# Joining residual, bias and gate to each expert's row inside the expert loop of an attention and mixture-of-experts block

## The chip, the cores and the metric

The kernel runs on one core of a Trainium2 chip. Times are microseconds (us) of one execution on the device. TensorE (PE in the profile) multiplies, VectorE (DVE), ScalarE (ACT) and GpSimd (POOL) work elementwise, SyncE (SP) issues most of the DMA transfers. A name with a q behind it (ACTq) is the instruction queue of that engine, with its register, wait and branch instructions.

## The reference

8 sequences of 512 tokens, model width 128. First comes linear attention with Fourier features and a layer norm over x plus its result, then a mixture of 8 experts of which each token takes the 2 with the largest logits, and a second layer norm:

```python
x = layernorm(x + attention(x))                       # 16 heads of 8, cos and sin features
logits = x @ Wr + br
route_w = softmax(logits); mask = the two largest
routed = route_w * mask / sum(route_w * mask)
h = relu(x @ W1[e] + b1[e])                           # 128 -> 512, for each chosen expert e
expert_out = h @ W2[e] + b2[e]                        # 512 -> 128
x = layernorm(x + sum_e routed[e] * expert_out[e])
```

With two experts kept, the weight of the first is the sigmoid of the gap between its logit and the second's, and that of the second is the sigmoid of minus the gap.

## The kernel before, in words

**Attention stage.** It goes over the sequences one after the other (`body`, 16 steps `u` each), its instructions interleaved by hand on all engines. Rows of x lie in on-chip memory with token t*128+p on partition p (`x_rows`). For each sequence the normalised rows go to `rows_s`, with two more columns (the number of the first expert, the row's place in the output); GpSimd scatters them to `routed_dram`, sorted by expert (L1293). ScalarE's `keep_rows` copies them to `x_all` for the last stage, and GpSimd keeps the two largest logits in `best`.

**Expert loop.** The sorted rows make 72 tiles of 128 rows, each of one expert. The loop (`tile_steps`) runs over groups of 8 tiles: the first and the last group are written out with fixed numbers, the seven between them are a loop whose waits and addresses are worked out in registers. A tile passes through these steps, on these engines and lines:

- SyncE loads the tile's rows to `xg` (L402), up to eight tiles ahead.
- TensorE transposes it (L687), VectorE takes that to `xgT` (L1134).
- ScalarE copies the expert's weights and biases, 1156 columns, to one of four slots `w_now` (`weights`, L835). It waits until VectorE has taken the output of the tile four places earlier (semaphore `y_e`), which used the slot before. At the start of a group it first reads the eight expert numbers of the group into registers (`entries`, L292).
- TensorE runs the first layer (L696), VectorE the relu (L1142), TensorE the second layer (L705), one tile later than the first: its order is first layer of tile k, second layer of k-1, transpose of k+2.
- VectorE adds b2 and takes the result to `y_row` (`output`, L1171, raises `y_e`). It also works out for each tile the rows' places, by four small instructions (`target_1` to `target_3`, L1152 to L1166).
- GpSimd scatters `y_row` to `expert_dram` (L1311): it waits for `y_e` and for the places, in this order.

Each engine takes its instructions in the order of its program.

**Last stage.** Two gates for all tokens are worked out before the loop (L1118 to L1122, with an exponential on ScalarE, L826). For each sequence SyncE loads the two experts' rows (L421, pieces of 512 bytes, four sequences ahead), ScalarE scales the first (L852), GpSimd adds x (L1335), VectorE adds the second times its gate (L1200, four instructions), then statistics (L1206, L1210), the power on GpSimd (L1320 to L1329), the norm on ScalarE (L862) and the store (L425). `y_sum` has two places, so VectorE's sum for sequence n waits for the norm of n-2 (`fin_ok`).

Of the kernel before, what the change touches and what calls it, by code (L numbers as in the profile page):

```python
# [27 lines left out]
P = 128  # L28
# [17 lines left out]
N_WLOADS = 11  # L46
# [11 lines left out]
XW = P + 2  # L58
N_TILES = 72
UNROLL = 8  # L60
Y_RING = 4
RING_X = UNROLL

# [17 lines left out]
def build(nc, x, proj, Wq, bq, Wk, bk, Wv, bv, Wo, bo, W1, b1, W2, b2, Wr, br,  # L81
# [4 lines left out]
    x_rows = x.rearrange("b (t p) d -> b p t d", p=P)  # L86
    out_rows = out.rearrange("b (t p) d -> b p t d", p=P)

    ctx = ExitStack()
    with ctx:  # L90
# [48 lines left out]
        best = sb("best", [P, TILES, TOPK])  # L139
# [36 lines left out]
        def take(n):  # L176
# [4 lines left out]
        xg = take(RING_X * XW).rearrange("p (r n) -> p r n", r=RING_X)  # L181
        xgT = take(2 * P).rearrange("p (r n) -> p r n", r=2)
# [3 lines left out]
        spare = take(UNROLL).rearrange("p (r n) -> p r n", r=UNROLL)  # L186
        y_at = take(UNROLL).rearrange("p (r n) -> p r n", r=UNROLL).bitcast(U32)
        ended = take(N_TILES * EXP).rearrange("p (i e) -> p i e", i=N_TILES)
        tiles_f = take(4 * EXP).rearrange("p (k e) -> p k e", k=4)
# [3 lines left out]
        gate = take(4 * TILES).rearrange("p (k t) -> p k t", k=4)  # L193
        y_back = take(Y_RING * TOPK * LEN).rearrange("p (r k t d) -> p r k t d", r=Y_RING, k=TOPK, t=LT)
# [28 lines left out]
            "y_ok", "bo_ok", "ln_stat", "ln_aggr", "ln_eps", "ln_pow", "ln_shift", "xn_ok", "x_kept", "xr_mm", "xr_ev",  # L223
# [4 lines left out]
            "w1_in", "b1_mm", "b1_ok", "b2_mm", "b2_ok", "gap_ok", "gap_exp", "gates_ok",  # L228

            "xT_t", "xT_e", "h_t", "h_e", "y_t", "y_e", "w_ok", "pick1", "pick2", "y_at_ok",  # L230

            "first_ok", "sum1", "sum2", "fin_stat", "fin_aggr", "fin_eps", "fin_rstd", "fin_mean", "fin_shift",
# [9 lines left out]
        y_in_sem = [sem(f"y_in{r}") for r in range(Y_RING)]  # L242
# [31 lines left out]

        def gate_of(k, n, t):

            return gate[:, 2 + k, n * LT + t:n * LT + t + 1]
# [39 lines left out]
        def _(sp):  # L317
# [50 lines left out]
            sp.dma_start(rows_s[:, :, P:XW], c_tok).then_inc(s["wload"], 16)  # L368
# [28 lines left out]
            def load_tile(i, r, row):  # L397
                if not isinstance(i, int):

                    hold(sp, "xT_t", UNROLL, i, r + 1 - RING_X)  # L400
                    hold(sp, "y_at_ok", UNROLL, i, r + 1 - RING_X)
                sp.dma_start(xg[:, r, :], routed_dram[bass.ds(row, P), :]).then_inc(x_in_sem[r], 16)  # L402
# [10 lines left out]
            back = expert_dram[0:TOPK * ROWS, :].rearrange("(k b t p) d -> b k p t d", k=TOPK, t=LT, p=P)  # L413

            for n in range(BATCH + Y_RING):
                if n < BATCH:
                    if n >= Y_RING:

                        sp.wait_ge(s["sum2"], n - Y_RING + 1)
                    for k in range(TOPK):  # L420
                        sp.dma_start(y_back[:, n % Y_RING, k, :, :], back[n, k]).then_inc(y_in_sem[n % Y_RING], 16)  # L421
                if n >= Y_RING:
                    m = n - Y_RING
                    sp.wait_ge(s["fin_ok"], m + 1)
                    sp.dma_start(out_rows[m], y_fin[:, m % 2, :, :]).then_inc(fin_sem[m % 2], 16)  # L425
# [302 lines left out]
        def _(act):  # L728
# [43 lines left out]
            def keep_rows(b):  # L772
                wait(act, "xn_ok", 1, b, 1)
                xb = x_all[:, b * LT:(b + 1) * LT, :] if isinstance(b, int) else x_all[:, bass.ds(b * LT, LT), :]
                act.activation(xb, rows_s[:, :, 0:P], ACT.Copy).then_inc(s["x_kept"], 1)


# [12 lines left out]
            def body(b, ph):  # L790
                first = isinstance(b, int) and b == 0
                last = isinstance(b, int) and b == BATCH - 1
                for u in range(UNITS):
# [8 lines left out]
                    if u == 10 and not first:  # L802
                        keep_rows(b - 1)
# [581 lines left out]
```

## Time and profile before

| what | value |
|---|---|
| median of three runs | 574.71 us (570.42 to 575.21) |
| the profiled execution, its own time | 576.13 us |
| its span, first to last instruction | 574.2 us |
| busy in the span: PE, DVE, ACT, POOL | 85%, 75%, 69%, 69% |
| mean granted TensorE clock | 0.923 |

The rows further down are of the profiled execution, which took 1.42 us more than the median. Its time has 1.9 us outside the span. Three stretches follow each other: attention to 390 us, the expert loop to 535 us, the last stage to the end.

### The profile page before, as it was taken

Reading aid. Unit: us, or ns where it says so; the run is one execution under the profiler, and the core shown is the slowest. Engines: PE = TensorE matmul, PEld = TensorE weight load, DVE = VectorE, ACT = ScalarE, POOL = GpSimd, SP = SyncE. Lnnn points to the kernel's source line nnn. Section 1 sums busy time; section 2 is a strip of 40 time slices with the busy share of each in tenths; the row PEclk is TensorE's granted clock in tenths of the full one; section 3 lists DMA queues with packets and bytes.
Section 4 is the critical chain, followed back from the end, with each engine's and each line's share of the span. In section 5 each row is a group of like instructions: output and inputs, shape, how many; then the busy total and the mean of one; then the engine's idle time right before and its main releaser. Section 6 shows DMA issues by size and latency. Waiting matters only on the chain.

```text
span 574.2 us, 14081 instructions
## 1 busy us (share of the span) xinstructions
PE 487.1 (85%) x4206; PEld 309.4 (54%) x4206; DVE 432.5 (75%) x1106; ACT 397.5 (69%) x489; POOL 393.9 (69%) x400
## 2 busy tenths in 40 slices
PE   5698799999998999999999898976999999999000
PEld 2443344444444444444444442766999999999000
DVE  5678968989988778978979886154777777777273
ACT  2497698898797798797898796205656565664284
POOL 2179689899899589789898967171454544545394
PEclk9699999999999999999999999556999999999555
DMA  4685305315216215216126035122222222221662
GB/s 111 159 191 163 102 29 152 99 32 165 83 51 172 58 33 163 84 48 164 48 78 162 25 111 158 63 66 65 73 66 69 69 74 70 71 71 42 186 191 73
DMA packets 59224, 55.78 MB, mean 97 GB/s; under 512 B 8759, under 2 KB 51369, under 8 KB 59177
## 3 DMA queue, kind: packets, MB, share of 16 engines
q1 hardware_dynamic: 53921, 45.80, 29.3%
q0 software_dynamic: 4352, 8.99, 4.8%
q8 instruction: 30, 0.49, 0.4%
q10 hardware_dynamic: 904, 0.36, 0.2%
q14 instruction: 17, 0.14, 0.1%
HBM read 37.16 MB, written 17.97 MB: 96 GB/s over the span
## 4 chain that ended last, share of the span: by engine, by line
PE 47%; POOL 23%; issue 11%; DVE 7%; ACT 5%; DMA 3%; SPq 0%; ACTq 0%; POOLq 0%; DVEq 0%
PE ang L696 12%; PE misc L705 11%; POOL feats L1224 5%; POOL routed_dram L1293 5%; PE misc L551 4%; PE ang L496 4%; PE misc L516 4%; POOL qk_f L309 3%; DVE turns L938 2%; DVE feats L946 2%; PE ang L487 2%; POOL parts L311 2%; PE ang L483 2%; POOL parts L313 2%; PE ang L687 1%
## 5 line engine op out<-in xcount | busy, mean ns | idle before, releaser
L938 DVE TENSOR_SCALAR turns<-ang 128x1024 f16<-128x1024 f32 x128 | 155.4, 1217 | 43.3 <-PE ang L487 27.0
L756 ACT ACTIVATE feats<-ang 128x1024 f32<-128x1024 f32 x128 | 131.9, 1031 | 58.9 <-PE ang L496 56.8
L1224 POOL TENSOR_TENSOR feats<-feats 128x1024 f32<-128x1024 f32 x56 | 108.9, 1947 | 45.1 <-ACT feats L757 44.8
L757 ACT ACTIVATE feats<-ang 128x1024 f32<-128x1024 f32 x128 | 132.0, 1031 | 0.0
L1311 POOL DMA_INDIRECT expert_dram<-feats x72 | 68.7, 955 | 76.3 <-DVE feats L1166 73.9
L835 ACT ACTIVATE feats<-weights_mem 128x1156 f32 x72 | 82.9, 1165 | 54.4 <-DVE feats L1171 42.4
L946 DVE TENSOR_TENSOR feats<-feats 128x1024 f32<-128x1024 f32 x72 | 102.1, 1418 | 0.7 <-ACT feats L757 0.6
L1293 POOL DMA_INDIRECT routed_dram<-rows_s,slots x64 | 80.6, 1259 | 18.9 <-issue 18.3
L496 PE MATMUL ang<-turns,negi 128*128 128x512 f16 x256 | 77.5, 384 | 5.4 <-DVE turns L938 4.6
L696 PE MATMUL ang<-feats 128*128 128x128 f32 x576 | 78.0, 279 | 0.0
L705 PE MATMUL misc<-feats 128*128 128x128 f32 x576 | 76.3, 276 | 0.0
L696 PEld LDWEIGHTS ang<-feats 128*128 128x128 f32 x576 | 71.6, 196 | 0.2 <-DVE feats L1134 0.2
L551 PE MATMUL misc<-feats,kv_pad 128*32 128x512 f32 x512 | 67.5, 602 | 4.6 <-POOL feats L1224 2.0
L705 PEld LDWEIGHTS misc<-feats 128*128 128x128 f32 x576 | 70.5, 193 | 0.1
L516 PE MATMUL misc<-feats,v_pad 128*32 128x256 f32 x1024 | 68.5, 385 | 1.6 <-POOL feats L1224 1.6
L1142 DVE TENSOR_TENSOR feats<-ang,feats 128x512 f32<-128x512 f32 x72 | 49.8, 691 | 21.7 <-PE ang L696 21.4
L483 PEld LDWEIGHTS ang<-proj_stk,weights_mem 72*128 72x128 bf16 x512 | 32.1, 101 | 39.8 <-issue 37.9
L516 PEld LDWEIGHTS misc<-feats,v_pad 128*32 128x32 f32 x1024 | 26.8, 109 | 39.7 <-issue 27.9
L483 PE MATMUL ang<-proj_stk,weights_mem 72*128 72x128 bf16 x512 | 40.9, 225 | 6.6 <-DMA weights_mem<-parts_dram 3.9
L487 PE MATMUL ang<-weights_mem,proj_stk 72*128 72x512 bf16 x128 | 38.4, 381 | 0.0
L496 PEld LDWEIGHTS ang<-turns,negi 128*128 128x128 f16 x256 | 21.4, 98 | 25.9 <-DVE turns L938 12.1
L1171 DVE TENSOR_TENSOR feats<-misc,feats 128x128 f32<-128x128 f32 x72 | 20.9, 290 | 9.9 <-PE misc L705 1.0
(155 smaller groups left out, 605.1 us busy)
## 6 DMA issues: line engine op xcount, KB each, us to landing
weights_mem<-parts_dram SPq DMA_DIRECT2D x192, 96.0 KB
parts_dram<-parts SPq DMA_DIRECT2D x16, 384.0 KB, 3.1
feats<-routed_dram SPq DMA_DIRECT2D x72, 65.0 KB, 1.8
feats<-expert_dram SPq DMA_DIRECT2D x16, 256.0 KB, 3.7
x_all<-attn_x SPq DMA_DIRECT2D x8, 256.0 KB, 5.3
weights_mem<-ffn_W SPq DMA_DIRECT2D x8, 256.0 KB, 3.3
out<-feats SPq DMA_DIRECT2D x8, 256.0 KB, 2.4
x_in<-attn_x SPq DMA_DIRECT2D x7, 256.0 KB, 3.1
```

What stands on the lines that cost most here:

```text
L483: mm = pe.matmul(a[:, at:at + FEAT], stk[:, 0, hg, g, tok:tok + P], proj_stk[:, :], start=(g == 0), stop=False, skip_group_check=True)
L496: mm = pe.matmul(ang[:, slot(ph, u), t * 512:(t + 1) * 512], negi[:, :], turns[:, u % 2, t * 512:(t + 1) * 512], start=False, stop=True, s ...
L516: mm = pe.matmul(misc[32 * g:32 * g + 32, 0, 0:2 * FEAT].rearrange("p (a m) -> p a m", a=2), v_pad[:, 2 * half + t, g, hg * PADH:(hg + 1) ...
L551: mm = pe.matmul(misc[32 * g:32 * g + 32, 1, :], kv_pad[:, a, g, hg * PADH:(hg + 1) * PADH], feats[:, 2 * hg + g // 2, a, (g % 2) * LEN:(g ...
L696: mm = pe.matmul(h_bank[r % 2][:, j * P:(j + 1) * P], w_now[:, r % W_RING, j * P:(j + 1) * P], xgT[:, r % 2, :], start=True, stop=True)
L705: mm = pe.matmul(y_bank[r % 2][:, 0:P], hidT[:, r % 2, j * P:(j + 1) * P], w_now[:, r % W_RING, AT_W2 + j * P:AT_W2 + (j + 1) * P], start= ...
L756: act.activation(f[:, 0, :], a, ACT.Sin, scale=TWO_PI)
L757: act.activation(f[:, 1, :], a, ACT.Sin, scale=TWO_PI / 2).then_inc(s["sines"], 1)
L938: dve.tensor_scalar(turns[:, u % 2, :], ang[:, slot(ph, u), :], MAGIC, -MAGIC, ALU.add, ALU.add)\
L946: dve.tensor_tensor(f, f, f, ALU.mult).then_inc(s["sq_v"], 1)
L1224: pool.tensor_tensor(f, f, f, ALU.mult).then_inc(s["sq_p"], 1)
L1293: pool.indirect_dma_start(routed_dram, bass.IndirectOffsetOnAxis(slots[:, k, t:t + 1], 0), rows_s[:, t, :], None).then_inc(s["scattered"], 16)
```

## The change

- x is read and the result written with token 4p+t on partition p, so that each partition's piece is 2048 bytes instead of 512; so are the experts' rows in the last stage. The constant places of the tokens are loaded in four transfers for that.
- A routed row has a third extra column, the gap of its two largest logits. `best`, `keep_rows` and the gates before the loop are gone.
- In the loop, GpSimd adds x and b2 for each tile (`add_input`), ScalarE scales the sum by the gate (`scale_input`), and `output` multiplies the second layer's result by the gate and adds the sum. As the two gates of a token add up to one, x is then in the sum of its two rows.
- The places are worked out for four tiles at once (`targets`), with the signed half gap; ScalarE makes four tiles' gates by one sigmoid (`gates`).
- The last stage adds two rows and normalises. Its 16 loads are all issued at once, into places of their own.

```diff
-        x_rows = x.rearrange("b (t p) d -> b p t d", p=P)
+        x_rows = x.rearrange("b (p t) d -> b p t d", t=LT)
...
@@ ScalarE, expert loop @@
+            def gates(i, q):
+                at = slice(q * QUAD, (q + 1) * QUAD)
+                wait(act, "gap_ok", TOPK, i, q + 1)
+                wait(act, "y_e", UNROLL, i, (q - 1) * QUAD)
+                act.activation(gate[:, at, :], gap[:, at, :], ACT.Sigmoid, scale=2.0).then_inc(s["gate_ok"], 1)
+                wait(act, "gate_ok", TOPK, i, q + 1)
+            def scale_input(i, r):
+                if r % QUAD == 0:
+                    gates(i, r // QUAD)
+                wait(act, "xb_ok", UNROLL, i, r + 1)
+                x_b = xb[:, r % W_RING, :]
+                act.activation(x_b, x_b, ACT.Copy, scale=gate[:, r, :]).then_inc(s["xbg_ok"], 1)
             def steps(i, head, tail):
                 if not tail:
                     x_e = entries(mybir.EngineType.Activation, tab_e, i, EXP - 1)
-                    for r in range(UNROLL):
+                for r in range(UNROLL):
+                    if not tail:
                         weights(i, r, x_e[r])
+                    if not (head and r < 1) and not (tail and r > 0):
+                        scale_input(*back(i, r, 1))
...
@@ VectorE, expert loop @@
+            def targets(i, q):
+                at = slice(q * QUAD, (q + 1) * QUAD)
...
+                for r in range(q * QUAD, (q + 1) * QUAD):
+                    wait(dve, x_in_sem[r], 16, i, 16)
+                    wait(dve, y_sem[r], 16, i, 0)
...
             def output(i, r):
                 wait(dve, "y_t", UNROLL, i, r + 1)
-                dve.tensor_tensor(y_row[:, r, :], y_bank[r % 2][:, 0:P], w_now[:, r % W_RING, AT_B2:AT_B1], ALU.add)\
+                wait(dve, "xbg_ok", UNROLL, i, r + 1)
+                wait(dve, y_sem[r], 16, i, 0)
+                dve.scalar_tensor_tensor(out=y_row[:, r, :], in0=y_bank[r % 2][:, 0:P], scalar=gate[:, r, :],
+                                         in1=xb[:, r % W_RING, :], op0=ALU.mult, op1=ALU.add)\
                     .then_inc(s["y_e"], 1)
...
+            targets(0, 0)
             x_evac_tile(0, 0)
...
@@ VectorE, last stage @@
-                dve.wait_ge(s["sum1"], n + 1)
+                dve.wait_ge(y_in_sem[n], 32)
...
-                for t in range(LT):
-                    ins = dve.scalar_tensor_tensor(out=y_sum[:, r, t, :], in0=y_back[:, n % Y_RING, 1, t, :],
-                                                   scalar=gate_of(1, n, t), in1=y_back[:, n % Y_RING, 0, t, :],
-                                                   op0=ALU.mult, op1=ALU.add)
+                dve.tensor_tensor(y_sum[:, r, :, :], y_back[:, n, 0, :, :], y_back[:, n, 1, :, :], ALU.add)\
...
@@ GpSimd, expert loop @@
+            def add_input(i, r):
+                wait(pool, x_in_sem[r % RING_X], 16, i, 16)
+                wait(pool, "w_ok", UNROLL, i, r + 1)
+                wait(pool, "y_e", UNROLL, i, r + 1 - W_RING)
+                pool.tensor_tensor(xb[:, r % W_RING, :], xg[:, r % RING_X, 0:P], w_now[:, r % W_RING, AT_B2:AT_B1],
+                                   ALU.add).then_inc(s["xb_ok"], 1)
             def steps(i, head, tail):
                 for r in range(UNROLL):
+                    if not tail:
+                        add_input(i, r)
                     if not (head and r < 1) and not (tail and r > 0):
                         j, q = back(i, r, 1)
                         hold(pool, "y_e", UNROLL, j, q + 1)
-                        hold(pool, "y_at_ok", UNROLL, j, q + 1)
+                        hold(pool, "y_at_ok", TOPK, j, q // QUAD + 1)
```

## Rows read from the trace of the kernel before

**Rows 1.** Stretch, length, then busy PE, PEld, DVE, ACT, POOL, PEclk, DMA share, GB/s:

```profile
396.00:532.00 136.00, 135.75 (x1210) 135.48 (x1209) 104.73 (x498) 78.61 (x68) 67.52 (x71) 1.00 0.24 66
```

**Rows 2.** Timeline of the expert loop: start, length, engine, line, tiles, idle before:

```profile
409.52 0.29 DVE L1171 TENSOR_TENSOR feats<-misc,feats 128x128 f32<-128x128 f32 x1
...
410.08 0.95 POOL L1311 DMA_INDIRECT expert_dram<-feats  x1 [0.95 <-DVE feats L1171]
...
411.21 0.97 PEld L696 LDWEIGHTS ang<-feats 128*128 128x128 f32 x8
...
411.41 0.29 DVE L1171 TENSOR_TENSOR feats<-misc,feats 128x128 f32<-128x128 f32 x1
...
411.83 1.17 ACT L835 ACTIVATE feats<-weights_mem 128x1156 f32 x1 [0.45 <-DVE feats L1171]
...
412.42 0.69 DVE L1142 TENSOR_TENSOR feats<-ang,feats 128x512 f32<-128x512 f32 x1 [0.31 <-PE ang L696]
412.59 0.96 POOL L1311 DMA_INDIRECT expert_dram<-feats  x1 [1.55 <-DVE feats L1166]
...
415.01 0.97 PEld L696 LDWEIGHTS ang<-feats 128*128 128x128 f32 x8
```

**Rows 3.** ScalarE alone in the loop, over the seam of two groups of eight:

```profile
419.41 1.17 ACT L835 ACTIVATE feats<-weights_mem 128x1156 f32 x1 [0.73 <-DVE feats L1171]
422.39 2.23 ACT L835 ACTIVATE feats<-weights_mem 128x1156 f32 x2 [1.81 <-issue]
```

**Rows 4.** ScalarE's table read in the loop (min/median/max ns):

```profile
L292 ACTq TENSOR_LOAD <-feats x3: 546/554/555, 404.4 to 435.0; - x3
```

**Rows 5.** ScalarE in the attention stage, and its loop-end instruction:

```profile
187.78 1.02 ACT L756 ACTIVATE feats<-ang 128x1024 f32<-128x1024 f32 x1 [2.90 <-PE ang L496]
...
L298 ACTq ALU_OP  x2: 35/35/35, 187.8 to 313.7; - x2
```

**Rows 6.** Single lines: a scaled copy, two GpSimd sums; two scatters back to back:

```profile
L852 ACT ACTIVATE feats<-feats x32: 384/386/402, 538.9 to 561.3; 128x128 f32<-128x128 f32 x32
...
L1335 POOL TENSOR_TENSOR feats<-feats,x_all x8: 1254/1262/1267, 540.3 to 561.8; 128x512 f32<-128x512 f32 x8
...
L1267 POOL TENSOR_TENSOR hot<-iota,pick_no x16: 239/241/1283, 91.5 to 374.8; 128x32 f32<-128x32 f32 x16
...
350.83 0.96 POOL L1293 DMA_INDIRECT routed_dram<-rows_s,slots  x1 [0.30 <-issue]
```

**Rows 7.** Timeline at the start of the loop:

```profile
390.10 4.01 SPq L402 DMA_DIRECT2D feats<-routed_dram  x8
...
392.65 0.29 DVE L1134 COPY feats<-ang 128x128 f32<-128x128 f32 x1 [2.47 <-PE ang L687]
...
395.72 0.15 DVE L1160 SCALAR_TENSOR_TENSOR feats<-feats 128x1 f32<-128x1 f32 x1
```

**Rows 8.** Timeline of the last stage:

```profile
538.87 1.28 ACT L852 ACTIVATE feats<-feats 128x128 f32<-128x128 f32 x4 [12.13 <-DMA feats<-expert_dram]
...
541.59 1.14 DVE L1200 SCALAR_TENSOR_TENSOR feats<-feats 128x128 f32<-128x128 f32 x4 [9.51 <-POOL feats L1335]
...
544.42 1.14 DVE L1200 SCALAR_TENSOR_TENSOR feats<-feats 128x128 f32<-128x128 f32 x4 [0.38 <-POOL feats L1335]
...
557.34 1.14 DVE L1200 SCALAR_TENSOR_TENSOR feats<-feats 128x128 f32<-128x128 f32 x4 [0.56 <-ACT feats L862]
...
563.61 1.14 DVE L1200 SCALAR_TENSOR_TENSOR feats<-feats 128x128 f32<-128x128 f32 x4 [0.56 <-ACT feats L862]
```

**Rows 9.** As rows 1, the last stage and a load of weights:

```profile
537.00:539.00 2.00, 0.00 (x0) 0.00 (x0) 0.00 (x0) 0.13 (x1) 0.00 (x0) 0.50 1.09 309
...
358.00:360.00 2.00, 1.62 (x12) 1.27 (x11) 1.43 (x5) 0.28 (x2) 1.70 (x2) 0.95 1.06 405
```

**Rows 10.** As rows 1, around two thin stretches of TensorE:

```profile
185.70:189.10 3.40, 2.04 (x16) 0.71 (x17) 1.74 (x2) 1.32 (x2) 2.57 (x3) 1.00 0.48 134
...
356.40:359.80 3.40, 2.22 (x18) 1.73 (x15) 1.23 (x4) 0.97 (x3) 2.64 (x3) 1.00 1.01 343
```

More of the change, by code:

```diff
@@ L45 @@
 KV_STEP = [4, 5, 6, 7, 8, 9, 10, 11]
[L46 removed]
+N_WLOADS = 14
 N_SETUP = 8
@@ L241, in build @@
         fin_sem = [sem(f"stored{r}") for r in range(2)]
-        y_in_sem = [sem(f"y_in{r}") for r in range(Y_RING)]
+        y_in_sem = [sem(f"y_in{r}") for r in range(BATCH)]
         block = ctx.enter_context(nc.Block())
@@ L366, in _ @@
                 sp.dma_start(dst, src).then_inc(s["wload"], 16)
-            sp.dma_start(rows_s[:, :, P:XW], c_tok).then_inc(s["wload"], 16)
+            own = c_tok.rearrange("(q t) s c -> s q t c", t=LT)
+            for q in range(LT):
+                sp.dma_start(rows_s[q * P // LT:(q + 1) * P // LT, :, P:P + 2], own[q]).then_inc(s["wload"], 16)
             sp.dma_start(b1_raw[:, :], b1.rearrange("e (j p) -> (e j) p", p=P)).then_inc(s["wload"], 16)
@@ L412, in _ @@
                 sp.wait_ge(y_sem[r], 16 * N_TILES // UNROLL)
[L413 to L425, printed above, removed]
+            back = expert_dram[0:TOPK * ROWS, :].rearrange("(k b p t) d -> b k p t d", k=TOPK, t=LT, p=P)
+            for n in range(BATCH):
+                for k in range(TOPK):
+                    sp.dma_start(y_back[:, n, k, :, :], back[n, k]).then_inc(y_in_sem[n], 16)
+            for n in range(BATCH):
+                sp.wait_ge(s["fin_ok"], n + 1)
+                sp.dma_start(out_rows[n], y_fin[:, n % 2, :, :]).then_inc(fin_sem[n % 2], 16)
             for r in range(2):
@@ L1158, in target_2 @@
[L1158 to L1161 removed]
+            def targets(i, q):
+                at = slice(q * QUAD, (q + 1) * QUAD)
+                now = 2 * QUAD * i + q * QUAD
+                cols = (lambda v: v[:, now:now + QUAD].unsqueeze(2)) if isinstance(now, int) \
+                    else (lambda v: v[:, bass.ds(now, QUAD)].unsqueeze(2))
+                for r in range(q * QUAD, (q + 1) * QUAD):
+                    wait(dve, x_in_sem[r], 16, i, 16)
+                    wait(dve, y_sem[r], 16, i, 0)
+                dve.tensor_tensor(first_pick[:, at, :], xg[:, at, P:P + 1], cols(e_w), ALU.is_equal)
+                dve.scalar_tensor_tensor(out=spare[:, at, :], in0=xg[:, at, P:P + 1], scalar=0.0, in1=cols(spare_f),
+                                         op0=ALU.is_lt, op1=ALU.mult).then_inc(s["pick1"], 1)
+                wait(dve, "pick1", TOPK, i, q + 1)
+                dve.scalar_tensor_tensor(out=gap[:, at, :], in0=first_pick[:, at, :], scalar=-0.5,
+                                         in1=xg[:, at, P + 2:XW], op0=ALU.add, op1=ALU.mult).then_inc(s["gap_ok"], 1)
+                wait(dve, "gap_ok", TOPK, i, q + 1)
+                dve.scalar_tensor_tensor(out=first_pick[:, at, :], in0=first_pick[:, at, :], scalar=-float(ROWS),
+                                         in1=xg[:, at, P + 1:P + 2], op0=ALU.mult, op1=ALU.add)\
@@ L1182, in steps @@
                     if not tail:
-                        target_3(i, r)
+                        if r == AHEAD:
+                            targets(i, 1)
+                        if r == AHEAD + QUAD and not (isinstance(i, int) and i == N_TILES // UNROLL - 1):
+                            targets(i + 1, 0)
                         if not (r >= UNROLL - 2 and isinstance(i, int) and i == N_TILES // UNROLL - 1):
                             x_evac_tile(*((i, r + 2) if r < UNROLL - 2 else (i + 1, r + 2 - UNROLL)))
+            targets(0, 0)
             x_evac_tile(0, 0)
```

103 lines of the change are left out of this document (25 added, 78 removed).

## The prediction

> **What bounds the kernel now.** I read the page first (its table of slices and its chain), then the stretches, and then the timeline of the stage that the change rewrites. In the expert loop TensorE is busy for 135.75 of 136.00 us [rows 1]: nothing else is waited for, and a tile costs what its two layers and one transpose cost, 1.90 us (two first layers two tiles apart: 415.01 - 411.21 = 3.80) [rows 2]. What matters there is how much room each of the other engines has before TensorE would wait for it. The reader should follow one slot of weights. VectorE has the output of tile k-4 at 411.41 + 0.29 = 411.70. ScalarE starts the copy for tile k at 411.83, 0.13 later, and has it 1.17 later, 1.30 after the output. TensorE wants it at 415.01, 3.31 after the output [rows 2]. So the weights have 2.0 us to spare, and that room is what pays for the seam between two groups, where ScalarE reads the eight expert numbers: from one copy's start to the next it takes 422.39 - 419.41 = 2.98 us there [rows 3], and TensorE notices nothing. In the last stage TensorE is idle and the end is set by a chain of small steps through VectorE, GpSimd and ScalarE: every second sequence starts 563.61 - 557.34 = 6.27 us after the one before it in the same place [rows 8].
>
> **Expert loop: a chain in place of the room.** The change puts one link after the other between the output of tile k-4 and the weights of tile k. ScalarE's order is now weights k-1, scale k-2, weights k; scale k-2 waits for GpSimd's sum k-2; and this sum stands in GpSimd's queue behind the send of tile k-4, which waits for the output of k-4. Link by link, from the end of that output:
> - Send starts: 0.89 (412.59 - 411.70, where waits are worked out in registers). In the two groups that are written out it is 0.27 (410.08 - 409.81) [rows 2].
> - Send: 0.95 [rows 2].
> - From send to sum: no row shows a sum right behind a send. Two sends are 0.30 apart [rows 6]; the gap lies between 0 and 0.30, and I take 0.15.
> - Sum of 128x128: rows have 128x512 at 1.26 and 128x32 at 0.24 [rows 6]. A line through them gives 0.45; the lower bound is 0.24, the upper 0.60, since single ones of the small kind took longer beside other work, up to 1.28.
> - Scale: 0.06 for the semaphore (an estimate, half of the 0.13 above), then 0.32 until the next copy can start (four take 1.28) [rows 8]; 0.39 alone [rows 6].
> - Copy of the weights 1.17, and 0.05 until TensorE has seen it.
>
> Sum: 0.89 + 0.95 + 0.15 + 0.45 + 0.06 + 0.32 + 1.17 + 0.05 = 4.04, where 3.31 is allowed. The weights are 0.73 late. From the start of a first layer to the output of the tile before it are 2.39 us (411.21 to 413.60, one tile after 411.70) [rows 2]; so the loop closes over three tiles, in 4.04 + 2.39 = 6.43 us instead of 5.70. Every third tile is late by 0.73.
>
> **The seam.** ScalarE's table read stands behind scale k-2 now, which waits; before, it stood behind a copy of weights that had nothing but the old output to wait for. Two things show that it can't start under the wait. In the attention stage ScalarE sat idle for 2.90 us before the sine of L756 at 187.78, and the loop-end instruction that stands behind it, which waits for nothing, ran at 187.8, with the sine and not 2.9 us before it [rows 5]. In the loop the table read of 0.55 us first runs at 404.4, right behind a copy's start [rows 4]. The Trainium skill, "Perfetto Trace Analysis", section "DVE / Act Engine Instruction", speaks against this: it lets an instruction that waits stand in a wait queue while the sequencer goes on to the next. By that rule the read would hide under the wait; the row on L298 doesn't bear it out, and its time is the first rival below. With the read in the chain, 2.98 stands where 0.32 stood: 4.04 - 0.32 + 2.98 = 6.70, and 6.70 + 2.39 = 9.09 for three tiles, 3.39 more than now.
>
> Following the tiles through a group: the seam tile is late by 3.39 against the tile three before it, then one more third tile by 0.73, then the next seam. A group of eight takes some 15.2 + 4.1 = 19.3 us. Over the loop: seven seams at 3.39 = 23.7; the seam behind the first written-out group, where the send starts 0.62 earlier, 2.8; seven inner lags at 0.73 = 5.1; in the written-out groups 0.11 at four places = 0.4. Together 32.0 us more.
>
> **What hides in the loop.** The four small instructions of VectorE for each tile become five for each four tiles. They come in one lump, about 0.7 us (five of 0.15 [rows 7]), but relu and output have 0.31 us of idle time a tile [rows 2] and the small ones are gone from the other tiles; and TensorE now waits longer than that for weights. Cost 0; if TensorE did not wait, at most 0.4 a lump, 18 lumps, 7 us. The new waits of `targets` for loads and sends are for things two tiles old. `output` gains a wait for the scaled sum: the links above have it 2.50 + 0.39 = 2.89 behind the output of two tiles before, and the output's own turn comes at 2 x 1.90 - 0.29 = 3.51, so it is there 0.6 us early; queued behind it on VectorE is the evacuation of a transpose. The sigmoid of four gates (0.3 us with its own wait) falls where ScalarE waits for the sum: 0. Of tables, ScalarE's copies and identities follow the sine now without a load, and I expect the same behind a sigmoid.
>
> **Start of the loop: +1.6.** VectorE does `targets(0, 0)` before the first evacuation, which is at 392.65 now. It waits for four loads instead of one; loads go out 0.5 us apart (eight in 4.01) [rows 7], so 1.5 later, less what the first transpose took, plus five small instructions: 1.6. Bounds 0.7 (the small ones alone) and 2.2.
>
> **Last stage: -5.7.** The first sum need not wait for scaling and x: it starts with the load at 538.9 and not at 541.59, -2.7 [rows 8]. In the chain of 6.27, four scalings of 1.14 become one sum of 128x512; nearest row L1142, 0.69 [rows 2], so -0.45; one of GpSimd's four steps in a row goes beside the others, -0.1 (an estimate: the wait between two of its steps). That leaves 5.72. From the first to the last of the eight sums it takes 563.61 - 541.59 = 22.0 us now. Then the second follows the first 2.4 later (now 544.42 - 541.59 = 2.83, less 0.45), and three rounds of 5.72 follow: 19.6, so -2.4. Behind the last sum 0.55 of the same chain is saved once more. Together 2.7 + 2.4 + 0.55 = 5.7. Pieces of 2048 bytes instead of 512: the 4 MB of loads move at some 309 GB/s now, and weights in pieces of 2048 bytes moved at 405 [rows 9], so 10 us instead of 14. All 16 loads stand before the first store: at 405 it just clears, at 309 the third norm waits some 3 us for it. Bounds -3 and -7.
>
> **Attention stage: 0.** ScalarE loses eight copies of 128x512; a copy is no more than L1142's 0.69 [rows 2], so at most 5.5 in all, but in the chain of waits the steps behind them are TensorE's, without a gap. The three more small loads and the larger pieces of x lie beside work. Bounds -2 and 0.
>
> **Sum.** 32.0 + 1.6 - 5.7 = +27.9 on the profiled execution: 576.13 + 27.9 = 604.0. That execution was 1.42 over the median of the runs, so 602.6. With GpSimd's sum at 0.24 and no gap, each of the eight seams and seven inner lags is 0.36 less, and the loop takes 27 us more instead of 32; with 0.60 and 0.30 each is 0.30 more, and it takes 37 more.
>
> **Rivals.**
> - The table read runs under the wait (the rule above). Then only the third tiles lag: 56 tiles of the loop are 18.7 such steps at 0.73, 13.6, and 0.4 outside: 576.13 + 14.0 + 1.6 - 5.7 - 1.4 = 584.6. Against it: [rows 5].
> - Not slower: the links fit into the 3.31. This decides at one place, where the send starts. If it starts 0.27 behind the output, as in the written-out groups [rows 2], gap and sum may take 0.49 together before the weights are late (3.31 less 0.27, 0.95, 0.06, 0.32, 1.17 and 0.05), which a sum of 0.24 to 0.45 would just meet; and the seam must not be late either. Then TensorE stays the bound and only the ends count: 576.13 + 1.6 - 5.7 - 1.4 = 570.6. Against it: in the loop part all sends of the timeline start 0.89 behind, and nothing in the change shortens that.
> - The clock falls. The seams leave TensorE idle for some 2.6 us. In the stretch from 185.70 it was busy 2.04 of 3.40 us and stayed at its full 2.4 GHz; after the one from 356.40, with 2.22 of 3.40, it fell to 1.2 [rows 10], so this can't be ruled out. At half clock the layers of 0.9 us each take twice that, +1.8 in the chain at each of eight seams, 14: 617.
>
> **How the numbers follow.** My sum 0.65; table read under the wait 0.08; not slower 0.07; clock 0.15; something else 0.05. The likeliest gives 602.6, with its own range 594 to 612. The range 583 to 622 takes in the first and the third rival and leaves out the second and the unknown. This kernel's measurement can tell about 1% from no change: faster by over 1% 0.04, within 1% 0.08, slower by over 1% 0.88.
>
> **What would show it.** TensorE's busy share in the loop falls to about 80%; its idle time is put down to ScalarE's copy L835 or the GpSimd sum behind it; groups of eight take 19 us, with one gap of some 2.6 us at each seam and shorter ones at every third tile; ScalarE's copies start right behind the scale. The last stage is some 6 us shorter. The prediction is wrong if the sum starts before the send of two tiles earlier is done, if the table read starts before the scale does, or if TensorE stays as busy as now.

## The result, and the profile after

The changed kernel takes 614.06 us (median of ten executions) against 573.50 for the kernel before on the same chip: a ratio of 1.0687, 95% interval 1.0652 to 1.0722. The ratio goes by the eight executions from 608.92 to 615.55 us and leaves out two of 622.55 and 626.44 us, whose granted clock was lower still (0.906 and 0.899 against 0.917 to 0.930). The prediction said 602.6 with a range of 583 to 622: slower, as it came, and 11.5 us short. The profiled execution took 608.14 us, 5.9 less than the median, with a granted clock of 0.932; its span is 606.3, which is 32.1 more than the span of the profiled execution before. Split at the places where the stages meet, in us:

| stretch | before | after | difference | forecast |
|---|---|---|---|---|
| start to the end of the last scatter of routed rows | 388.46 | 383.51 | -4.95 | 0 |
| from there to the end of the loop's first output | 9.98 | 11.70 | +1.7 | +1.6 |
| first to last output of the expert loop | 133.65 | 174.31 | +40.7 | +32.0 |
| last output to the end | 42.1 | 36.8 | -5.3 | -5.7 |

The loop's first and last output, in the kernel before and in the changed one:

```profile
398.14 0.29 DVE L1171 TENSOR_TENSOR feats<-misc,feats 128x128 f32<-128x128 f32 x1 [0.35 <-PE misc L705]
...
531.79 0.29 DVE L1171 TENSOR_TENSOR feats<-misc,feats 128x128 f32<-128x128 f32 x1 [0.69 <-PE misc L705]
```

```profile
394.86 0.35 DVE L1162 SCALAR_TENSOR_TENSOR feats<-misc,feats 128x128 f32<-128x128 f32 x1 [0.29 <-PE misc L702]
...
569.17 0.35 DVE L1162 SCALAR_TENSOR_TENSOR feats<-misc,feats 128x128 f32<-128x128 f32 x1 [0.70 <-PE misc L702]
```

The stretch of [rows 1] in the changed kernel (length, then busy PE, PEld, DVE, ACT, POOL, granted clock, DMA share, GB/s):

```profile
396.00:532.00 136.00, 110.71 (x910) 106.35 (x909) 78.37 (x232) 79.04 (x121) 77.48 (x110) 0.96 0.20 54
```

TensorE, busy for 135.75 of 136 us before, is busy for 81% of it, and the granted clock is no longer full. Next the slot of weights that the prediction followed, now with the changed kernel's lines: L1162 output, L1311 send, L1300 GpSimd's sum, L840 scale, L822 copy of the weights, L693 first layer. The first six rows are a seam, the last six a tile inside a group:

```profile
442.16 0.35 DVE L1162 SCALAR_TENSOR_TENSOR feats<-misc,feats 128x128 f32<-128x128 f32 x1 [0.20 <-PE misc L702]
...
443.46 0.98 POOL L1311 DMA_INDIRECT expert_dram<-feats  x1 [0.52 <-issue]
...
444.48 0.41 POOL L1300 TENSOR_TENSOR feats<-feats 128x128 f32<-128x128 f32 x1
...
444.92 0.40 ACT L840 ACTIVATE feats<-feats 128x128 f32<-128x128 f32 x1 [0.49 <-POOL feats L1300]
...
447.88 1.17 ACT L822 ACTIVATE feats<-weights_mem 128x1156 f32 x1 [2.55 <-DVE feats L1162]
...
449.28 0.48 PE L693 MATMUL ang<-feats 128*128 128x128 f32 x2 [2.51 <-ACT feats L822]
...
451.47 0.35 DVE L1162 SCALAR_TENSOR_TENSOR feats<-misc,feats 128x128 f32<-128x128 f32 x1 [0.22 <-PE misc L702]
...
452.79 0.98 POOL L1311 DMA_INDIRECT expert_dram<-feats  x1 [2.95 <-ACT feats L822]
...
453.81 0.42 POOL L1300 TENSOR_TENSOR feats<-feats 128x128 f32<-128x128 f32 x1
...
454.26 0.40 ACT L840 ACTIVATE feats<-feats 128x128 f32<-128x128 f32 x1 [2.20 <-POOL feats L1300]
454.56 1.15 ACT L822 ACTIVATE feats<-weights_mem 128x1156 f32 x1
...
455.82 0.68 PE L693 MATMUL ang<-feats 128*128 128x128 f32 x4 [0.59 <-issue]
```

Read the second slot first, against [rows 2]. The output ends at 451.82; the send starts 0.97 later, the sum 0.04 behind the send, the scale 0.03 behind the sum, the copy 0.30 behind the scale's start, and the first layer runs at 455.82: 4.00 us, where 3.31 is allowed and 4.04 was forecast. In the seam the same chain has 447.88 - 444.92 = 2.96 between scale and copy, and takes 449.28 - 442.51 = 6.77 (forecast 6.70). The 2.55 that the copy's row puts down to the output is the table read: ScalarE had nothing to wait for there, since that output was 5.4 us old.

The next rows are stretches around two seams that look alike: ahead of the first layer and just behind its start, first one seam, then the next:

```profile
424.60:428.00 3.40, 1.37 (x13) 1.13 (x11) 2.13 (x9) 1.13 (x2) 1.88 (x3) 1.00 0.16 43
428.00:431.40 3.40, 3.12 (x14) 3.13 (x15) 0.69 (x1) 2.94 (x6) 1.00 (x2) 0.50 0.13 37
...
445.50:449.00 3.50, 1.27 (x12) 1.03 (x10) 2.05 (x9) 1.12 (x2) 2.08 (x3) 1.00 0.21 53
...
448.00:452.00 4.00, 2.72 (x24) 2.72 (x25) 1.22 (x3) 3.89 (x6) 1.45 (x2) 1.00 0.11 33
```

TensorE did 1.37 of 3.40 us ahead of the one and 1.27 of 3.50 ahead of the other. At the first the clock was down to 0.50, its lower level of 1.2 GHz, when the new group's first layer started; at the second it stayed at 2.4. The outputs of tile 7 of three groups in a row show the price:

```profile
431.96 0.35 DVE L1162 SCALAR_TENSOR_TENSOR feats<-misc,feats 128x128 f32<-128x128 f32 x1 [0.80 <-PE misc L702]
...
472.56 0.35 DVE L1162 SCALAR_TENSOR_TENSOR feats<-misc,feats 128x128 f32<-128x128 f32 x1 [1.03 <-PE misc L702]
```

With the one at 451.47 above, the group between is 19.51 us long (forecast 19.3) and the next, with a fall of the clock at its end, 21.09. Four of the eight seams have such a fall. The delay shows between the outputs of tiles 6 and 7 of a group, because TensorE runs the second layer of tile 7 behind the first layer of the next group's tile 0. The time from the one output to the other is what a seam takes in the text below: 1.90 us before; in the changed kernel 4.05 to 4.36 without a fall, 5.39 to 5.93 with one, and 5.07 at the seventh, where GpSimd pauses (last section).

The start of the loop, against [rows 7], with the last scatter, and the two windows of ten microseconds in which TensorE works out the experts' biases, before and after:

```profile
382.55 0.96 POOL L1283 DMA_INDIRECT routed_dram<-rows_s,slots  x1 [0.30 <-issue]
384.99 4.01 SPq L404 DMA_DIRECT2D feats<-routed_dram  x8
...
388.76 0.16 DVE L1141 TENSOR_TENSOR feats<-feats 128x4 f32<-128x4 f32 x1 [9.96 <-DMA feats<-routed_dram]
...
389.51 0.48 DVE L1117 COPY feats<-ang 128x128 f32<-128x128 f32 x2
```

```profile
360.00:370.00 10.00, 10.00 (x40) 8.55 (x39) 0.52 (x5) 1.65 (x4) 1.64 (x5) 0.50 0.13 45
```

```profile
360.00:370.00 10.00, 7.21 (x51) 6.12 (x50) 2.26 (x21) 4.22 (x8) 2.71 (x8) 1.00 0.16 61
```

The first evacuation (389.51) stands behind `targets`, which waited for its fourth load until 388.76. The kernel before (upper window) had its clock at 1.2 GHz from 359.8 on, the changed one (lower) only from 370.0. That accounts for the -4.95 of the first stretch: up to 358 us the same instructions of the two traces are at most 0.6 us apart. Why the clock fell later is the last experiment's question.

The last stage, against [rows 8] and [rows 9]:

```profile
575.68 0.69 DVE L1193 TENSOR_TENSOR feats<-feats 128x512 f32<-128x512 f32 x1 [6.16 <-DMA feats<-expert_dram]
...
581.64 0.69 DVE L1193 TENSOR_TENSOR feats<-feats 128x512 f32<-128x512 f32 x1 [1.80 <-ACT feats L860]
...
586.96 3.19 ACT L860 ACTIVATE feats<-feats 128x128 f32<-128x128 f32 x8 [3.78 <-DMA out<-feats]
...
588.71 0.69 DVE L1193 TENSOR_TENSOR feats<-feats 128x512 f32<-128x512 f32 x1 [3.16 <-ACT feats L860]
...
594.52 0.69 DVE L1193 TENSOR_TENSOR feats<-feats 128x512 f32<-128x512 f32 x1 [1.91 <-ACT feats L860]
```

```profile
584.00:586.00 2.00, 0.00 (x0) 0.00 (x0) 1.48 (x9) 0.00 (x0) 1.92 (x7) 0.50 1.05 399
```

Rounds of two sequences take 5.96, 7.07 and 5.81 us instead of 6.27. In the long one the third norm (586.96) waited for the first store, which was issued at 581.56, behind loads that moved at 399 GB/s until about 587, and took 5.31 us.

### The profile page after: what moved, and what is told of

Same layout as the page of the kernel before. It is cut to its first block, busy times and chain, and to the rows that moved or that the text cites. A ratio compares the mean times of both kernels' runs of the same rounds, so it can differ in the third digit from the quotient of the medians.

```text
span 606.3 us, 14225 instructions
## 1 busy us (share of the span) xinstructions
PE 493.9 (81%) x4206; PEld 311.5 (51%) x4206; DVE 425.7 (70%) x880; ACT 408.8 (67%) x539; POOL 418.3 (69%) x464
## 4 chain that ended last, share of the span: by engine, by line
PE 37%; POOL 25%; issue 16%; DVE 8%; ACT 6%; DMA 4%; ACTq 2%; POOLq 0%; SPq 0%; DVEq 0%
PE ang L693 8%; PE misc L702 7%; POOL feats L1215 5%; POOL routed_dram L1283 5%; PE misc L548 4%; PE ang L493 4%; PE misc L513 3%; POOL expert_dram L1311 3%; POOL qk_f L308 2%; DVE turns L931 2%; DVE feats L939 2%; PE ang L484 2%; POOL parts L310 2%; ACTq L291 2%; PE ang L480 2%
## 5 line engine op out<-in xcount | busy, mean ns | idle before, releaser
L1311 POOL DMA_INDIRECT expert_dram<-feats x72 | 70.7, 982 | 78.3 <-DVE feats L1162 51.2
L693 PE MATMUL ang<-feats 128*128 128x128 f32 x576 | 83.5, 291 | 30.5 <-ACT feats L822 17.8
L822 ACT ACTIVATE feats<-weights_mem 128x1156 f32 x72 | 82.9, 1153 | 22.7 <-DVE feats L1162 17.4
L693 PEld LDWEIGHTS ang<-feats 128*128 128x128 f32 x576 | 74.7, 203 | 36.0 <-issue 28.4
L702 PE MATMUL misc<-feats 128*128 128x128 f32 x576 | 79.0, 282 | 0.0
L702 PEld LDWEIGHTS misc<-feats 128*128 128x128 f32 x576 | 73.4, 199 | 0.1
L840 ACT ACTIVATE feats<-feats 128x128 f32<-128x128 f32 x72 | 28.8, 400 | 55.1 <-POOL feats L1300 53.7
L480 PEld LDWEIGHTS ang<-proj_stk,weights_mem 72*128 72x128 bf16 x512 | 32.1, 101 | 40.1 <-issue 39.1
L1162 DVE SCALAR_TENSOR_TENSOR feats<-misc,feats 128x128 f32<-128x128 f32 x72 | 25.1, 349 | 16.6 <-PE misc L702 14.8
```

Source lines behind the costliest of these rows:

```text
L693: mm = pe.matmul(h_bank[r % 2][:, j * P:(j + 1) * P], w_now[:, r % W_RING, j * P:(j + 1) * P], xgT[:, r % 2, :], start=True, stop=True)
L702: mm = pe.matmul(y_bank[r % 2][:, 0:P], hidT[:, r % 2, j * P:(j + 1) * P], w_now[:, r % W_RING, AT_W2 + j * P:AT_W2 + (j + 1) * P], start= ...
L1311: pool.indirect_dma_start(expert_dram, bass.IndirectOffsetOnAxis(y_at[:, q, :], 0), y_row[:, q, :], None).then_inc(y_sem[q], 16)
```

## The experiments

**The table read ahead of the waiting scale.** In `steps` of ScalarE, the scale of tile 6 moves behind the read of the next group:

```diff
                 for r in range(UNROLL):
+                    if r == 0 and not head:
+                        scale_input(*back(i, 0, 2))
                     if not tail:
                         weights(i, r, x_e[r])
-                    if not (head and r < 1) and not (tail and r > 0):
+                    if not (head and r < 1) and not (tail and r > 0) and r < UNROLL - 1:
                         scale_input(*back(i, r, 1))
```

> Only ScalarE's order at a seam differs from the changed kernel: the table read comes right behind the copy for tile 7, and the scale of tile 6 behind the read. If the read is a link of the chain, because ScalarE's sequencer stands still under the scale's wait, it now runs while the sum is still on its way: the copy for tile 0 starts 2.98 + 0.31 = 3.3 us behind the copy for tile 7 instead of some 5.3, so each of eight seams loses about 2.0 us (16 in all), and the clock no longer falls at them (four falls in the profile at some 1.5 us, 6). Expected 592 us, 586 to 598. If the read runs under the wait anyway, nothing changes: 614 us, within 1%.

Measured 593.83 us, ratio 1.0342 [1.0282, 1.0402]. ScalarE over a seam of this kernel:

```profile
443.44 1.15 ACT L822 ACTIVATE feats<-weights_mem 128x1156 f32 x1
446.13 0.40 ACT L840 ACTIVATE feats<-feats 128x128 f32<-128x128 f32 x1 [1.54 <-issue]
446.44 1.15 ACT L822 ACTIVATE feats<-weights_mem 128x1156 f32 x1
```

From copy to copy 3.00 us; groups take 17.9 instead of 19.5, and the clock stays at 2.4 GHz all through the loop. Nothing but the place of the read in ScalarE's program was changed, so before it did not run under the wait of the scale. The read is a link of the chain, and the first rival is out.

**The sum one tile earlier on GpSimd.**

```diff
                 for r in range(UNROLL):
-                    if not tail:
-                        add_input(i, r)
+                    if head and r == 0:
+                        add_input(0, 0)
+                    if not tail and not (r == UNROLL - 1 and isinstance(i, int) and i == N_TILES // UNROLL - 1):
+                        add_input(*((i, r + 1) if r < UNROLL - 1 else (i + 1, 0)))
```

> Only GpSimd's order differs from the changed kernel: the sum of x and b2 for tile k+1 is issued before the send of tile k-1, one tile earlier than now. If the chain from the output of tile k-4 over send and sum to the weights of tile k is the whole loss, it is cut here: the scale no longer waits, the read at the seam falls back into the 2.0 us of room that the weights had before, TensorE is busy all through the loop again at 1.90 us a tile, and the time is that of before with the start (+1.7) and the last stage (-5.3): 573.5 - 3.6 = 570 us, 566 to 575. If the loss is the added work itself (longer outputs on VectorE, sums on GpSimd beside them), the order does nothing: above 600 us.

**The scale one tile later on ScalarE**, with GpSimd as in the changed kernel:

```diff
-                    if not (head and r < 1) and not (tail and r > 0):
-                        scale_input(*back(i, r, 1))
+                    if not (head and r < 2) and not (tail and r > 1):
+                        scale_input(*back(i, r, 2))
```

> Only ScalarE's order differs from the changed kernel: the scale of tile k-2 stands behind the copy for tile k instead of ahead of it; GpSimd keeps its order, so its sum still stands behind the send of two tiles earlier. By the chain the cut is as good here as on GpSimd: the copy waits only for the output of tile k-4 again, and the time is 570 us, 566 to 576, the same as with the earlier sum within 1%. If the sum behind the send is itself what costs (GpSimd late for good), the output waits for the scale instead and the time stays above 590.

Measured 594.52 us (1.0301 [1.0246, 1.0355]) and 590.49 us (1.0265 [1.0233, 1.0298]): the two edits are worth the same within 1%, but both miss the 570. ScalarE at a seam, in the kernel with the earlier sum:

```profile
447.09 0.40 ACT L840 ACTIVATE feats<-feats 128x128 f32<-128x128 f32 x1 [0.18 <-POOL feats L1300]
450.05 1.17 ACT L822 ACTIVATE feats<-weights_mem 128x1156 f32 x1 [2.56 <-issue]
```

The expectation was wrong, not the chain. The edits shorten it by one tile, 1.9 us, and don't cut it: in the first the sum stands behind the send of three tiles earlier, in the second the scale comes one tile later, and in both the scale still waits for the sum. In the last five tiles of a group that is enough, with copies 0.2 to 1.1 us behind the output four tiles back. At the seam 2.96 comes on top: the copy starts 3.4 to 3.5 behind that output at most seams, where 3.31 - 1.17 - 0.05 = 2.1 is allowed. Groups take 17.1 us.

**Both together** (the edits of the first and the second experiment).

> The two reorderings together: the table read ahead of the scale of tile 6 (ScalarE) and the sum one tile earlier (GpSimd). Apart they left groups of 17.9 and 17.1 us, and the earlier sum alone left the copy for tile 0 at 3.4 us behind the output four tiles back, where some 2.1 are allowed: the sum still stood behind a send, one tile further back, and the read behind the scale. Together the copy for tile 0 starts 3.3 us behind the copy for tile 7, which starts 0.8 to 1.0 behind its own output: some 2.3 behind the output of four tiles back, 0.2 late. With two lumps of targets a group at 0.2 each a group takes 15.8 us instead of 15.2, the loop some 6 us more than before, and the time is 575.5 + 6 - 3.6 = 578 us, 572 to 584. If the chain over GpSimd is not what is left, it stays near the 590 of the single ones.

Measured 577.13 us, ratio 1.0039 [1.0007, 1.0071]. TensorE in its loop:

```profile
398.00:537.00 139.00, 136.95 (x1192) 133.22 (x1190) 101.51 (x294) 100.47 (x154) 99.81 (x140) 1.00 0.22 63
```

The seam's copy starts 2.11 behind its output, and groups take 15.86. With the order of two engines alone the loop lost 35 of its 41 us (the clock's part among them). So the added work itself (72 sums, 72 scales, the longer outputs) costs at most the 5.6 us that are left, of which the spread targets below leave 2.0; the rest was the order of the waits.

**The clock.** Matmuls into an unused bank ahead of tile 0 of each group; nothing uses what they compute.

```diff
+                    if r == 0 and not head and not tail:
+                        for _ in range(16):
+                            pe.matmul(banks[5][:, 0:P], ident[:, :], ident[:, :], start=True, stop=True)
                     if not tail:
                         first_layer(i, r)
```

> The changed kernel with 16 matmuls of 128x128 into an unused bank ahead of the first layer of tile 0 of each group, 2.1 us of work in a gap of 2.3 to 2.5; they compute nothing that is used. If the seams of 5.1 to 5.9 us (four in the profile) against 4.35 are the clock at 1.2 GHz, it stays at 2.4 GHz now, all seams take 4.35, and the time falls by 1.5 us for each fall that the runs have, four to eight of them: 602 to 608 us, and the runs lie closer together. If the larger seams have another cause, 614 us as now; if the filler itself delays the first layer, over 614.

Measured 615.54 us (1.0720 [1.0661, 1.0780]), which told nothing at first:

```profile
429.41 3.74 PE L713 MATMUL ang<-ident 128*128 128x128 f32 x32
```

Each call runs as two matmuls (the eight of a first layer come from four calls, too), so the filler was 3.74 us long and put the first layer off. The seams took 5.05 to 5.32, the clock was 1.00 throughout. With 8 calls:

> As the run with filler matmuls at the seams, but half of them: its 16 calls ran as 32 matmuls in 3.74 us, longer than the gap, and put the first layer off by 0.8; 8 calls should take 1.9 us, inside the gap of 2.3 to 2.5. If the larger seams are the clock alone, it stays at 2.4 GHz in the loop and every seam takes 4.35: the loop loses the 5.8 us that four falls cost in the profile, and the time is 606 to 609 us. If the clock falls all the same or the larger seams have another cause, 614.

Measured 606.34 us (1.0581 [1.0517, 1.0645]). The filler at a seam, and the loop:

```profile
425.83 1.95 PE L713 MATMUL ang<-ident 128*128 128x128 f32 x16
```

```profile
395.00:563.00 168.00, 153.57 (x1324) 148.66 (x1322) 100.70 (x295) 101.61 (x155) 99.89 (x141) 1.00 0.18 53
```

Seven of the eight seams take 3.8 to 4.4 us, the seventh 5.06 (see the pause below), none of them 5.4 to 5.9; the loop takes 168.13 us instead of 174.31. So the clock was worth 6.2 us in the profiled execution, some 1.5 for each of four falls, and about as much between the ratios, 1.0687 and 1.0581.

**The sum twice**, to weigh a link:

```diff
+                pool.tensor_tensor(xr_T[:, r % W_RING * P:(r % W_RING + 1) * P], xg[:, r % RING_X, 0:P],
+                                   w_now[:, r % W_RING, AT_B2:AT_B1], ALU.add)
                 pool.tensor_tensor(xb[:, r % W_RING, :], xg[:, r % RING_X, 0:P], w_now[:, r % W_RING, AT_B2:AT_B1],
```

> The changed kernel with GpSimd's sum done twice (the first of the two into columns that nothing reads): the link from send to scale grows by 0.45 us. By the chain each of eight seams, seven inner lags and four lags in the written-out groups grows by as much: 8.6 us more than the changed kernel, 622 to 624 us. If GpSimd's sum were beside the path, nothing: 614.

Measured 616.45 us, 1.0725 [1.0673, 1.0778]: by the time alone not to be told from the changed kernel. The trace has the two sums, and the last outputs of two groups with no fall of the clock between them:

```profile
446.71 0.43 POOL L1300 TENSOR_TENSOR xr_T<-feats 128x128 f32<-128x128 f32 x1
...
447.07 0.42 POOL L1302 TENSOR_TENSOR feats<-feats 128x128 f32<-128x128 f32 x1
...
456.09 0.35 DVE L1162 SCALAR_TENSOR_TENSOR feats<-misc,feats 128x128 f32<-128x128 f32 x1 [0.22 <-PE misc L702]
...
476.56 0.35 DVE L1162 SCALAR_TENSOR_TENSOR feats<-misc,feats 128x128 f32<-128x128 f32 x1 [0.22 <-PE misc L702]
```

From the one to the other it is 20.47 us for a group instead of 19.51, 0.96 more, where a seam and an inner lag at 0.45 make 0.90. The loop takes 180.55, 6.2 more, with three falls instead of four (some 1.5 each), so some 7.8 with as many. The link has the weight that the chain gives it. Of the 8.6 expected only 2.4 show between the medians, because these four executions kept more of the clock: 0.932 to 0.938 was granted, against 0.917 to 0.930 in the eight of the changed kernel. At the same 0.932 two of them took 616.85 and 617.09 us and the profiled one of the changed kernel 608.14: 8.7 and 9.0 us less, of which 1.3 may be the chip (574.80 and 573.50 for the kernel before).

**Three small edits on top of both orders.** `targets` in three parts on three tiles, the first `targets` behind the first two evacuations, and the stores of the last stage issued by ScalarE:

```diff
-                        if r == AHEAD:
-                            targets(i, 1)
...
+                        if r == 0 and not head:
+                            targets(i, 0, 2)
+                        if AHEAD <= r < AHEAD + 3:
+                            targets(i, 1, r - AHEAD)
...
-            targets(0, 0)
             x_evac_tile(0, 0)
             x_evac_tile(0, 1)
+            targets(0, 0)
...
                 ins.then_inc(s["fin_ok"], 1)
+                act.wait_ge(s["fin_ok"], n + 1)
+                act.dma_start(out_rows[n], y_fin[:, n % 2, :, :]).then_inc(fin_sem[n % 2], 16)
```

> The two reorderings, and three more edits that are read in their own stretches. The five small instructions of targets are spread over three tiles: groups come down from 15.8 to 15.3. The first targets stand behind the first two evacuations again: from the last scatter to the first output 1.6 us less than in the changed kernel. The stores of the last stage are issued by ScalarE on its own queue, so that the third norm doesn't wait for a store behind the loads (5.3 us in the changed kernel): the fifth sum comes 1.2 earlier. In all 575.5 + 1 (loop) - 6.5 (last stage) = 570 us, 565 to 575, so faster than before by about 1%. If another wait takes the place of one of these, that stretch stays as in the changed kernel.

Measured 570.91 us, ratio 0.9927 [0.9898, 0.9956]. Two of three came: groups take 15.27 to 15.32 (16.53 with the pause in the seventh), and from the last scatter to the first output it is 9.05 us instead of 11.70 (10.40 in the last kernel below, which has the same edit). The stores did not:

```profile
542.95 0.38 ACTq L863 DMA_DIRECT2D out<-feats  x1
...
548.15 1.65 ACT L859 ACTIVATE feats<-feats 128x128 f32<-128x128 f32 x4 [3.12 <-DMA out<-feats]
```

On a queue of its own the first store took 5.12 us, as long as behind the loads in SyncE's queue (5.31). The Trainium skill, "DMA: Bandwidth & Descriptors", section "Queues, rings and completion order", has each DMA engine take turns between the queues that have work; by that the store would not have to wait until the loads are through. The rows don't bear it out. From the store's issue at 542.95 to 545.80 every packet that moved was of the loads' queue:

```profile
q1 hardware_dynamic: 613, 1.12, 105.0%
```

The first packet of the store's queue moved at 545.81, when the loads were nearly done. What held it till then the runs don't show.

**No place used twice in the last stage.** On top of the last kernel's orders and targets, the sum is written over the first row and the norm over the second, and the stores are on SyncE again:

```diff
-                if n >= 2:
-                    dve.wait_ge(s["fin_ok"], n - 1)
-                dve.tensor_tensor(y_sum[:, r, :, :], y_back[:, n, 0, :, :], y_back[:, n, 1, :, :], ALU.add)\
+                dve.tensor_tensor(y_back[:, n, 0, :, :], y_back[:, n, 0, :, :], y_back[:, n, 1, :, :], ALU.add)\
...
-                if n >= 2:
-                    act.wait_ge(fin_sem[n % 2], 16 * (n // 2))
...
-                    ins = act.activation(y_fin[:, r, t, :], y_sum[:, r, t, :], ACT.Identity,
+                    ins = act.activation(y_back[:, r, 1, t, :], y_back[:, r, 0, t, :], ACT.Identity,
```

> As the run with the spread targets, but the stores are back on SyncE, and in the last stage the sum is written over the first row, the norm over the second, and the small results have eight places: no sum waits for the norm of two sequences earlier, and no norm for a store. In that run the first store took 5.1 us behind the loads although it had a queue of its own, and the third norm waited 3.1 us for it; so the queue was not what held it, and with a place for each result nothing waits for it. VectorE then has a sum, statistics and aggregates back to back, 0.70 + 0.88 + 0.39 = 1.97 us a sequence, GpSimd 2.0: the eighth sum comes 6.6 + 7 x 2.0 = 20.6 us behind the last output of the loop instead of 27.4, the last stage takes some 31 us instead of 37.3, and the time is 571 - 6.3 = 564.6 us, 562 to 568, faster than before by 1.7%. If the loads are what limits (4 MB at 390 GB/s are 10.8 us, over at 14), the sums come later than that; if the stores at the end pile up, the stage stays above 34.

Measured 565.61 us against 576.99 for the kernel before on that chip, ratio 0.9809 [0.9777, 0.9841]: 1.9% less than the kernel before, with an interval clear of 1. Its first and last sums:

```profile
538.47 0.69 DVE L1194 TENSOR_TENSOR feats<-feats 128x512 f32<-128x512 f32 x1 [6.14 <-DMA feats<-expert_dram]
...
552.33 0.66 DVE L1194 TENSOR_TENSOR feats<-feats 128x512 f32<-128x512 f32 x1
```

Eight sums in 13.9 us instead of 20.8; the last stage takes 29.99.

**The kernel before, twice more**, one execution each, for the clock ahead of the loop.

> The kernel before, unchanged, to see where the clock falls ahead of the loop. In its trace it fell at 359.8 us, in the ten traces of the changed kernel and its variants between 364 and 375, with the last scatter done 5 us earlier in the changed kernel. If that differs from execution to execution, one of two more traces of the kernel before has the fall at 364 or later, and the end of the last scatter at 383 to 386 us instead of 388.5. If the change is what puts it off, both have it near 360 and 388.5.

> The kernel before once more, as the run beside it: a fall at 364 us or later in at least one of the two if it is chance, near 360 in both if the change puts it off.

Measured 573.66 and 577.03 us. The window of the biases in the first and in the second:

```profile
360.00:370.00 10.00, 8.06 (x57) 6.67 (x55) 2.63 (x16) 3.54 (x9) 3.18 (x6) 1.00 0.34 125
```

```profile
360.00:370.00 10.00, 10.00 (x39) 8.53 (x40) 1.33 (x9) 1.65 (x4) 2.49 (x5) 0.52 0.18 66
```

The clock fell at 370.0 in one and at 360.4 in the other, and the last scatter was done at 384.76 and 389.60. So the kernel before does either, with some 5 us between them, and the -4.95 need not come from the change. Nine of the ten traces of the changed kernel and its variants have the fall at 370 or later and one at 364, against one of three of the kernel before; whether the change makes a late fall likelier stays open. The loop took 133.65 and 133.64 us.

## Why the prediction was right, and where it fell short

- **The links.** Send start 0.89 to 0.97 (forecast 0.89), gap to the sum 0.03 (0.15; bounds 0 to 0.30), sum 0.41 to 0.47 (0.45), semaphore 0.03 (0.06), scale to copy 0.29 to 0.31 (0.32), read at the seam 2.96 (2.98). The step that carried the forecast, a chain in place of the room, is shown by the slots above, by both reorderings together, which take away 35 us (6.2 of them the clock's), and by the doubled sum.
- **Loop +32.0, measured +40.7: the term that was mis-sized.** Without falls of the clock it is 168.13 - 133.65 = 34.5. In that, a group of eight is 19.51 and not 19.3, and GpSimd's pause in the seventh group (below) adds 1.5, which the forecast did not have. The other 6.2 is the clock.
- **The clock** was held apart as a rival, at all eight seams with 1.8 each, or not at all, with a chance of 0.15. It fell at four in the profiled execution, at 1.5 each. The forecast for the likeliest case should have had a part of it: [rows 10] showed both outcomes, behind stretches in which TensorE was busier (2.04 and 2.22 of 3.40 us) than at these seams (1.37 of 3.40, 1.27 of 3.50).
- **Start +1.6, measured +1.72** (11.2 to 12.8 us in the eight kernels with the first `targets` in that place, 9.6 to 10.0 in three traces of the kernel before); moving it back took it away.
- **Attention 0, measured -4.95**: the two profiled executions differ in where the clock fell ahead of the loop, and the last experiment shows the kernel before doing either. This offset more than half of what the loop lacked, so that the forecast for the profile (604.0, measured 608.1) came near partly by luck.
- **From the profile to the median.** The forecast for the profile was 4.1 us short, that for the median 11.5. It let the changed kernel's profile stand 1.42 over the median, as that of before did; it stands 5.9 under it, with the highest granted clock of all its executions (0.932). The others spent more time at 1.2 GHz, perhaps with more than four falls in the loop; in which stage is not on record.
- **Last stage -5.7, measured -5.3.** First sum -3.35 (forecast -2.7), eight sums -1.25 (-2.4), behind them -0.74 (-0.55). What the eight sums lack is the wait of the third norm for a store, which the forecast left open between 309 and 405 GB/s; the loads ran at 322 to 399, and it came.
- **Targets at no cost, as long as TensorE waits anyway**: nothing speaks against it, but no run tried it on the changed kernel alone. Where TensorE hardly waits, a lump shows: both orders together have 15.86 for a group, spread over three tiles it is 15.3. The bound of 0.4 a lump held.
- **Rivals.** The table read under the wait is out by the first experiment, "not slower" by the result. [rows 5], which the prediction held against the first, does not carry it: the 2.90 us were waited by a register instruction ahead of the sine in ScalarE's queue (first row below, kernel before; it ran 0.03 behind the end of L496), and not by the sine. What shows it is the seam of the changed kernel: ScalarE's queue ran nothing between the copy's start at 443.28 and the scale's at 444.92, which waited for the sum, and the table read only behind that (second row). So the read's place was forecast rightly from a row that did not show it.

```profile
L252 ACTq ALU_OP  x1: 35/35/35, 187.7 to 187.7; - x1
...
L291 ACTq TENSOR_LOAD <-feats x1: 544/544/544, 445.3 to 445.3; - x1
```

## What to carry to other kernels

Before putting an instruction that waits into the order of an engine, follow what stands behind it until the chain closes on itself, and count its links against the room that the bottleneck leaves: six links, read from rows or bounded by them, gave 4.04, and 4.00 was measured. A chain that crosses a loop's seam must be paid there, too: moving a link by one tile helped inside the groups and not at the seam, where a register read stood behind the wait; put such a read ahead of the wait. And a bottleneck that begins to wait may lose its clock as well, so a forecast of idle time on TensorE needs a share of that.

## What the runs showed that I had not expected

- Two seams with nearly the same idle time differ in whether the clock falls, 4.35 against 5.4 to 5.9 us; two microseconds of unused matmuls held it at all eight.
- GpSimd stands still before the send of tile 49, in the traces of all eleven kernels. The row of the changed kernel, then that of the kernel before:

```profile
519.57 0.99 POOL L1311 DMA_INDIRECT expert_dram<-feats  x1 [1.91 <-issue]
```

```profile
493.82 0.96 POOL L1311 DMA_INDIRECT expert_dram<-feats  x1 [2.55 <-DVE feats L1166]
```

  The send starts 2.5 us behind the output instead of 0.9. Before, the room for the weights hid it; in the chain it costs 1.5. Its cause is open.
- A store on its own queue waited as long as one behind the loads, 5.12 against 5.31 us.
